# Attention: causal mask of the row maxima moved from TensorE to VectorE, its groups reordered, prologue interleaved

## The diff under test

- The causal mask of the row maxima is no longer added by TensorE. The reduction on VectorE (`tensor_reduce`, one operand) becomes `tensor_tensor_reduce`, which adds a table (zeros, then the triangle of -1e30) and takes the maximum, and writes the sums back over the scores in PSUM. A row is added to the constants for it; `mask_qk_b` goes.
- The 12 groups of a unit come in another order, and those that stand beside the second scores of two heads now belong to one of the other two heads. The wait for a bank moves behind the mask of the second scores.
- The maxima of a unit, 128 x 16, are turned by one transpose into 16 x 128, instead of four into 4 x 512; the two operations that split them work on 128 columns instead of 512.
- Prologue: the maxima of unit 0 start after two projections instead of six, and the other four stand between their groups; the values' matmuls stand between the groups of unit 1. The 24 filling matmuls ahead of step 0 become 10 in the norm's wait, and 16 between groups.
- The loop of VectorE over steps 1 to 12 is written out; those of the other engines stay.

```diff
-MAXIMA = [(r, blocks) for r in range(4) for blocks in ((QT - 2, 0), (QT - 1,), (1,))]
+MAXIMA = [(2, (3,)), (3, (3,)), (0, (3,)), (2, (2, 0)), (0, (2, 0)), (1, (1,)),
+          (3, (2, 0)), (2, (1,)), (1, (3,)), (3, (1,)), (1, (2, 0)), (0, (1,))]
...
-MAX_FIRST = [0, 2, 3, 5, 6, 8, 9, 10]
-MAX_SECOND = {0: 1, 2: 4, 4: 7, 7: 11}
+MAX_FIRST = [0, 2, 3, 4, 6, 8, 9, 10]
+MAX_SECOND = {0: 1, 3: 5, 4: 7, 7: 11}
...
+        CAUSAL = K[:, CONST_AT["zeros"][0]:CONST_AT["mask_qk"][1]]
...
-        mx = sb("mx", [P, 2, QT, 4])
-        nm = sb("nm", [4, 2, SEQ], F32R)
+        mx = sb("mx", [P, 2, 4, QT])
+        nm = sb("nm", [4 * QT, 2, P], F32R)
...
-                        ins = dve.tensor_reduce(mx[:, j % 2, qt, r:r + 1], B[g % 2][:, at:at + P * (qt + 1)], AX, ALU.max)
-                        at += P * (qt + 1)
+                        n = P * (qt + 1)
+                        part = B[g % 2][:, at:at + n]
+                        ins = dve.tensor_tensor_reduce(part, part, CAUSAL[:, SEQ - n:SEQ], 1.0, NEG, ALU.add, ALU.max,
+                                                       mx[:, j % 2, r, qt:qt + 1])
+                        at += n
...
-                max_lo(6, 0, 0)
                 for g in range(NMAX):
                     maxima(1, 1, g)
+                    if g == 1:
+                        max_lo(6, 0, 0)
                 step(0, 0, 0, 7, "abm")
-                with dve.Fori(0, 3) as i:
-                    ch.loop(i, 4)
+                for i in range(3):
...
             def attention(s):
-                norm(s)
+                norm(s, lambda: busy(10, B[2]))
...
-                    for qt in range(QT):
-                        ins = pe.transpose(B[6][0:4, P * qt:P * qt + P], mx[:, j % 2, qt, :], IDENT)
-                    ins.then_inc(s["a_full"], 1)
+                    pe.transpose(B[6][0:4 * QT, 0:P], mx[:, j % 2, :, :].rearrange("p r q -> p (r q)"), IDENT).then_inc(s["a_full"], 1)
...
-                def rows_mask(u, g):
-                    _, blocks = MAXIMA[g]
-                    bank = B[g % 2]
-
-                    pe.wait_ge(s["mx"], NMAX * u + g)
-
-                    at = P * blocks[0]
-                    for n, _ in enumerate(blocks):
-                        pe.matmul(bank[:, at + P * n:at + P * n + P], ident_b[:, :], mask_qk_b[:, :],
-                                  start=(n == 0), stop=False, skip_group_check=True)
...
                 def rows(u, j, g):
-                    rows_mask(u, g)
+
+                    pe.wait_ge(s["mx"], NMAX * u + g)
                     rows_scores(j, g)
...
                     if beside is not None:
-                        rows_scores(*beside)
+                        rows(*beside, MAX_FIRST[x])
...
+                    if beside is not None and x in MAX_SECOND:
+                        rows(*beside, MAX_SECOND[x])
...
-                for n in range(6):
-                    project(n, 0, n // 2, n % 2)
+                for n in range(2):
+                    project(n, 0, 0, n)
                 pe.wait_ge(s["a_free"], 2)
                 for g in range(NMAX):
                     rows(0, 0, g)
-                max_rows(6, 0, 0)
-                for t in range(TILES):
-                    ins = pe.matmul(B[2 + t // 4][:, P * (t % 4):P * (t % 4) + P], xt_tile(t), wv[:, :],
-                                    start=True, stop=True)
-                    if t % 4 == 3:
-                        ins.then_inc(s["v_ps"], 1)
+                    if g < 4:
+                        project(2 + g, 0, 1 + g // 2, g % 2)
+                    else:
+                        busy(1, B[2])
+                pe.wait_ge(s["a_free"], 6)
                 for g in range(NMAX):
                     rows(1, 1, g)
-                busy(24)
+                    if g == 1:
+                        max_rows(6, 0, 0)
+                    if g < 8:
+                        for t in (2 * g, 2 * g + 1):
+                            ins = pe.matmul(B[2 + t // 4][:, P * (t % 4):P * (t % 4) + P], xt_tile(t), wv[:, :],
+                                            start=True, stop=True)
+                        if g % 2:
+                            ins.then_inc(s["v_ps"], 1)
+                    else:
+                        busy(2, B[7])
                 pe.wait_ge(s["v"], 4)
                 step(0, 0, 0, 7, "abm")
```

More of the change, by code:

```diff
@@ L121 @@
 SPLITS = len(SPLIT_ORDER)
-CONST_PARTS = [("ident", P), ("upper", P), ("mask_qk", P), ("mask_kq", P), ("rev", E),
+CONST_PARTS = [("ident", P), ("upper", P), ("zeros", SEQ - P), ("mask_qk", P), ("mask_kq", P), ("rev", E),
                ("q_lo", 1), ("k_lo", 1), ("k_one", 1), ("iota", CAP),
@@ L225, in program @@
         ones_b = sb("ones_b", [P, P], BF16)
-        mask_qk_b = sb("mask_qk_b", [P, P], BF16)
         mask_kq_b = sb("mask_kq_b", [P, P], BF16)
@@ L368, in program @@
         o_all = ei_f[:, 0:TOK].rearrange("p (t c) -> p t c", t=TILES)
-        o_T = over("o_T", "nm", 0, [P, 4 * P], F32)
+        o_T = sb("o_T", [P, 4 * P])
         o_rows = ei_f[:, TOK:2 * TOK].rearrange("p (t c) -> p t c", t=TILES)
@@ L939, in max_hi @@
                         act.wait_ge(s["nm_dma"], 32 * u)
-                    act.activation(nm[:, 0, :], B[6][0:4, :], ACT.Identity, scale=-1.0).then_inc(s["nm_hi"], 1)
+                    act.activation(nm[:, 0, :], B[6][0:4 * QT, 0:P], ACT.Identity, scale=-1.0).then_inc(s["nm_hi"], 1)
                 def step(u, j, base, do):
@@ L1049, in tables @@
                 dve.tensor_copy(upper_b[:, :], const_part("upper"))
-                dve.tensor_copy(mask_qk_b[:, :], const_part("mask_qk"))
                 dve.tensor_copy(mask_kq_b[:, :], const_part("mask_kq")).then_inc(consts_up, 1)
@@ L1378, in max_lo @@
                     dve.wait_ge(s["nm_hi"], u + 1)
-                    dve.scalar_tensor_tensor(nm[:, 1, :], B[6][0:4, :], -1.0, nm[:, 0, :].bitcast(F32),
+                    dve.scalar_tensor_tensor(nm[:, 1, :], B[6][0:4 * QT, 0:P], -1.0, nm[:, 0, :].bitcast(F32),
                                              ALU.mult, ALU.subtract).then_inc(s["nm"], 1)
@@ L1436, in attention @@
                         split(2 + g // 2, 1 + g // 4, 1 + g // 4, g // 2 % 2)
-                max_lo(6, 0, 0)
                 for g in range(NMAX):
                     maxima(1, 1, g)
+                    if g == 1:
+                        max_lo(6, 0, 0)
                 step(0, 0, 0, 7, "abm")
-                with dve.Fori(0, 3) as i:
-                    ch.loop(i, 4)
+                for i in range(3):
                     for n in range(4):
                         step(4 * i + 1 + n, i + (1 + n) // 4, (1 + n) % 4, 10 + 16 * i + 4 * n, "abmo")
-                    ch.end(3)
                 done = TILES - QT
@@ L1571, in give, with norm @@
                 ins.then_inc(prep_ps, 1)
-            def norm(s):
+            def norm(s, fill=None):
                 for t in range(TILES):
+                    if t == TILES - 4 and fill is not None:
+                        fill()
                     pe.wait_ge(ln["xn"], TILES * s["half"] + t + 1)
@@ L1847, in mixture1, with busy @@
                 turn(UNITS1 - 1)
-            def busy(n):
+            def busy(n, bank):
                 for _ in range(n):
-                    pe.matmul(B[7], ident_b[:, :], ident_b[:, :].unsqueeze(1).to_broadcast([P, 4, P]), start=True, stop=True)
+                    pe.matmul(bank, ident_b[:, :], ident_b[:, :].unsqueeze(1).to_broadcast([P, 4, P]), start=True, stop=True)
             def attention(s):
-                norm(s)
+                norm(s, lambda: busy(10, B[2]))
                 pe.wait_ge(prep_sb, len(gives))
@@ L1899, in rows_scores @@
                         ins = pe.matmul(bank[:, at:at + hi_k], qs[j][h, P * qt:P * qt + P],
-                                        ks[j][h, 0:hi_k], start=False, stop=True, skip_group_check=True)
+                                        ks[j][h, 0:hi_k], start=True, stop=True, skip_group_check=True)
                         at += hi_k
@@ L1947, in step @@
                     for x in range(8):
-                        if "b" in do:
-                            rows_mask(u + 2, MAX_FIRST[x])
-                        scores(u, j, x, ((j + 2) % 4, MAX_FIRST[x]) if "b" in do else None)
+                        scores(u, j, x, (u + 2, (j + 2) % 4) if "b" in do else None)
                         if x == 0 and "a" in do:
@@ L1962, in step @@
                             n += 1
-                        if "b" in do and x in MAX_SECOND:
-                            rows(u + 2, (j + 2) % 4, MAX_SECOND[x])
                         if x < 2 and "o" in do:
```

## The program it belongs to

```python
q_lat = jnp.einsum('bqhd,hdl->bhql', q, k_eff)
attn = jnp.einsum('bhql,bkl->bhqk', q_lat, c_kv) / sqrt(hs)
causal = jnp.tril(jnp.ones((T, T), dtype=bool))
attn = jnp.where(causal[None, None], attn, -jnp.inf)
attn = jax.nn.softmax(attn, axis=-1)
y_lat = jnp.einsum('bhqk,bkl->bhql', attn, c_kv)
y = jnp.einsum('bhql,hld->bqhd', y_lat, v_eff).reshape(B, T, C)
...
x = x + _L0_attn_ref(_layernorm(x, axis=-1), ...)
```

## Baseline

| | before |
|---|---|
| time, median (range) | 1224.75 us (1219.59 to 1227.73) |
| profiled execution: its time, its span | 1222.42 us, 1220.6 us |
| PE busy in the span | 983.5 us (81%) |
| DVE busy in the span | 779.6 us (64%) |
| ACT busy in the span | 568.8 us (47%) |
| POOL busy in the span | 468.5 us (38%) |
| maxima on DVE (line 1389) | 256 instructions, 117.7 us busy |

### Profiler output for the unedited kernel

One profiled execution on the slowest core, in us unless ns is written; L12 is line 12 of the kernel. 1 busy time (PEld: TensorE's weight loads), 2 busy tenths in 40 slices (PEclk: granted clock), 3 DMA queues, 4 the chain that ended last, 5 costly groups with the idle time before them and its releaser, 6 DMA issues.

```text
span 1220.6 us, 16538 instructions
## 1 busy us (share of the span) xinstructions
PE 983.5 (81%) x5478; PEld 678.2 (56%) x5478; DVE 779.6 (64%) x1584; ACT 568.8 (47%) x987; POOL 468.5 (38%) x394
## 2 busy tenths in 40 slices
PE   2899988999999989699987769991288758699920
PEld 2466666555555545366667558881166636588810
DVE  5677755466666652767775567773578964767732
ACT  2366643155555554256655638770121215477710
POOL 1155510100000000145555367615578832776245
PEclk8899998699999985699998879996589967899975
DMA  4022310000000002012203034642101120247622
GB/s 135 1 70 70 97 50 1 1 2 3 2 1 1 1 3 70 0 35 70 75 29 95 18 108 128 185 56 60 34 7 20 26 43 9 77 148 154 98 63 66
DMA packets 97720, 64.51 MB, mean 53 GB/s; under 512 B 39888, under 2 KB 82046, under 8 KB 97662
## 3 DMA queue, kind: packets, MB, share of 16 engines
q1 hardware_dynamic: 91774, 51.70, 14.1%
q0 software_dynamic: 5888, 12.07, 6.5%
HBM read 36.74 MB, written 12.06 MB: 40 GB/s over the span
## 4 chain that ended last, share of the span: by engine, by line
PE 54%; DVE 21%; issue 10%; ACT 7%; POOL 5%; DMA 2%; DVEq 1%; SPq 0%; POOLq 0%
PE banks L1899 6%; PE banks L1589 6%; PE banks L1590 5%; PE banks L1591 5%; DVE normed L1166 5%; ACT hid_high L853 5%; POOL y_rows L745 5%; PE banks L1936 4%; PE banks L2032 3%; PE banks L1630 3%; PE banks L1864 3%; PE banks L1888 2%; PE banks L1706 2%; PE banks L1924 2%; DVE wide L1175 2%
## 5 line engine op out<-in xcount | busy, mean ns | idle before, releaser
L1389 DVE TENSOR_REDUCE mx<-banks 128x1 f32<-128x384 f32 (+3 forms) x256 | 117.7, 488 | 82.4 <-PE banks L1899 81.7
L948 ACT ACTIVATE wide<-banks 128x1024 f32<-128x1024 f32 (+3 forms) x128 | 90.1, 704 | 117.3 <-PE banks L1924 117.0
L732 POOL DMA_INDIRECT x_rows<-xn_d,idx_u x120 | 120.9, 1007 | 58.2 <-issue 32.0
L1169 DVE TENSOR_TENSOR hid_low<-normed,hid_high 120x512 fp32r<-120x512 f32 x96 | 92.0, 958 | 67.0 <-ACT hid_high L853 67.0
L1274 DVE TENSOR_TENSOR hid_low<-hid_full,hid_high 128x512 fp32r<-128x512 f32 x120 | 83.2, 693 | 44.7 <-ACT hid_high L892 38.8
L853 ACT ACTIVATE hid_high<-normed 120x512 fp32r<-120x512 f32 x96 | 60.6, 632 | 88.2 <-DVE normed L1166 87.9
L745 POOL DMA_INDIRECT y_rows<-y_d,pos_u x64 | 60.5, 945 | 82.5 <-DMA y_d<-y_turned 63.6
L1899 PE MATMUL banks<-aarena 32*128 32x384 f32 (+3 forms) x256 | 91.2, 396 | 0.0
L1589 PE MATMUL banks<-ei_high,w_high 128*120 (+1 forms) x192 | 80.6, 420 | 5.1 <-DVE ei_low L1146 2.8
L1580 PE MATMUL banks<-consts,normed 128*128 128x128 f32 x96 | 22.0, 401 | 76.0 <-DVE normed L1072 65.0
L890 ACT ACTIVATE hid_full<-banks,be1c 128x512 f32<-128x512 f32 x96 | 67.7, 705 | 26.3 <-PE banks L1591 22.6
(11 more groups left out here) (280 smaller groups left out, 2548.8 us busy)
## 6 DMA issues: line engine op xcount, KB each, us to landing
warena<-in_L_ffn_w_kernel SPq DMA_DIRECT2D x32, 344.0 KB, 3.2
y_d<-y_turned SPq DMA_DIRECT2D x30, 256.0 KB, 3.0
warena<-in_L_ffn_wo_kernel SPq DMA_DIRECT2D x16, 300.0 KB
spare_uh<-u_high SPq DMA_DIRECT2D x14, 256.0 KB, 4.2
spare_ul<-u_low SPq DMA_DIRECT2D x14, 256.0 KB, 4.4
spare_dh<-d_high SPq DMA_DIRECT2D x14, 256.0 KB, 4.6
spare_dl<-d_low SPq DMA_DIRECT2D x14, 256.0 KB, 4.7
u<-in_L_ffn_We SPq DMA_DIRECT2D x1, 2048.0 KB
```

Of the source, the lines that this page charges most:

```text
L732: pool.indirect_dma_start(x_t[:, v % 3, k, :], None, xn_d[:, :], bass.IndirectOffsetOnAxis(ap=idx_u[:, 4 * TILE_ORDER[v] + k:4 * TILE_ORDE ...
L1389: ins = dve.tensor_reduce(mx[:, j % 2, qt, r:r + 1], B[g % 2][:, at:at + P * (qt + 1)], AX, ALU.max)
```

## Expected

The prediction took TensorE to bound the steps of the first attention; 24 us from 14 steps and 10 us from the prologue, together 34 us, gave 1190 us, between 1173 and 1209.

## On the chip

Change in run time: +1.6%.

| | before | changed |
|---|---|---|
| time, median (range) of 10 runs each, side by side | 1225.66 us (1219.12 to 1233.52) | 1244.72 us (1238.59 to 1256.31) |
| changed / before, 95% interval | | 1.0163 (1.0123 to 1.0202) |
| profiled execution: its time, its span | 1222.42 us, 1220.6 us | 1253.81 us, 1252.0 us |
| mean granted clock of TensorE in that execution | 0.873 | 0.821 |

The change makes the kernel 1.6% slower. Its profiled execution is one of the longer ones of the changed kernel, so the traces lie further apart than the medians.

What follows compares the result with a forecast made beforehand.

Steps and rivals of the forecast that it cites:

- 14 steps at the full clock: First attention: each of 14 steps was to shorten by 1.7 us, 24 us in all.
- The size of a step at the full clock: One step of the first attention was put at 12.9 us, with some waits between TensorE and VectorE coming back.
- TensorE's part: TensorE in a step of the first attention, 14.70 us busy before, was to fall to about 12.7 us.
- the price of the masks: Removing 16 mask matmuls from TensorE in each step: 3.6 us of records, about 1.2 us counted on the path.
- VectorE's part: VectorE's work in a step, 9.87 us before, was to become 10.3 to 11.1 us with the two-operand reduction.
- The prologue: Before the steps: values' and filling matmuls leave the chain, maxima start some 2 us earlier, about 4 us lost; 10 us gained.
- The named rival: Steps: the two-operand reduction costs VectorE double, about 17.5 us a step, so about 1254 us; slower by over 1% got 0.08.

## Looking back

### Why the prediction was wrong

The prediction was 1190 us, faster by 3%; measured was 1244.72 us against 1225.66, slower by 1.6%.

**The main cause of the slowdown is TensorE's clock.** The change leaves TensorE with less work and with short waits inside the steps of the first attention, and the chip then grants it 1.2 instead of 2.4 GHz for long stretches. A step takes 19.8 us there instead of 13.97. With ten useless matmuls added to each step of the changed kernel, TensorE has more work and shorter waits, the clock stays at 1.00 through the steps (from 260 to 425 us), and the kernel takes 0.9932 of the time of before instead of 1.0163; the medians are 1220.52 and 1244.72 us. With the prologue of before put back as well it takes 0.9856 (1210.88 us), still 21 us above the forecast. The 14 steps took 204.7 us before, 228.7 in the trace of the changed kernel and 195.0 with the clock held by the added matmuls.

**The step that failed: 14 steps at the full clock.** The prediction took 1.7 us off each of 14 steps, 24 us in all, and priced the half clock only for the start of step 0. It counted on waits coming back between TensorE and VectorE, but gave them no price other than their length, and gave none to the smaller work. Before, TensorE's matmuls waited for nothing from 261 to 440 us, and the clock was 1.00 all that time. After, they wait at up to four places of a step for at most 0.5 us each, and the clock fell at 322 us, after some 30 us at 1.00. The Trainium skill, "TensorE: Matmul & The Clock Gate", section "A second HAM failure mode: psum-queue depth-cycling", tells of a kernel in which "the PE micro-idles between MM groups frequently enough that HAM oscillates" (HAM is its name for what sets the clock). The trace here agrees that the clock goes back and forth with waits this short, with steps of 13.97 and of 19.8 us in turn; no run here shows that the waits themselves do it.

**The size of a step at the full clock was wrong too.** Predicted were 12.9 us, measured 13.97, so a step gained 0.65 us instead of 1.7 (both from the 14.62 us between transposes; from the 14.70 us that the prediction quotes for a step, its 12.9 would be 1.8 less). TensorE's part was nearly right: about 12.7 us of work forecast, 58.40 us busy in 66 us measured, which is 12.4 us a step. So was the price of the masks in it: 1.2 us forecast, and with them alone left out of the kernel before TensorE was busy for 121.37 of 124 us, 13.6 us a step against 14.62. VectorE's part was too high: 10.3 to 11.1 us forecast, 46.97 in 66 us or 9.9 us measured, as before the change. The new operation adds 11 to 51 ns to a maximum (708 against 692 ns for 512 columns, 332 against 281 for 128), and the next instruction starts together with its read-out of 142 ns; the smaller split saves as much (274 ns against 668). What was missed is that neither engine's sum sets the step any more; the hand-overs do. A piece of the chain of waits of the changed kernel at the full clock:

```profile
401.38 0.44 PE banks L1890
401.82 0.02 issue
401.84 0.04 DVE banks L1391
401.88 0.58 issue
402.46 0.14 DVE mx L1391
402.60 0.61 DVE aarena L1374
403.21 0.04 issue
403.26 0.28 PE banks L1873
```

TensorE fills a bank with scores, VectorE reduces it and reads the result out, splits a projection (line 1374), and only then may TensorE put the next transpose into the bank that the projection held. Adding ten matmuls a step to the changed kernel did not move the 13.97 us, so TensorE's work does not set it. Which hand-over does was not tested.

**The prologue lost time where 10 us were to be gained.** The prediction let the values' matmuls (4.45 us before) and the filling ones (7.56 us) leave the chain. They did not. On the chain they now stand between the groups of maxima, each delaying the group behind it, and from about 209 us on at the half clock (0.51 from 208 to 244 us). The values now take up about 9 us of the chain (eight pieces of 0.85 to 1.15 us), and the filling matmuls about 11 (3.16 us, eight of 0.54, four of 0.97). The ten in the norm's wait held up the last transposes, so the first projection came at 204.57 instead of 202.76 us. With the clock held in the steps by added matmuls, the kernel takes 0.9856 of before with the old prologue and 0.9932 with the new, about 9 us more; the transpose in step 0 comes at 248.33 and 256.88 us there. How much of that is the order and how much the half clock was not separated.

**The named rival was another one.** Slower was to come from VectorE's operation costing double. It did not cost that, and with the clock held the same operation goes with steps of 13.97 us against 14.62 before. That the kernel did come out slower does not speak for this rival.

**What the half clock shows of the other parts.** At the half clock TensorE is busy all the time, so the step there measures its work. In the kernel before with only the masks of the row maxima left out (51.00 of 51 us busy) it is 23.22 us; in the changed kernel (41.89 of 42 us busy), with the reordered groups, the single transpose and the mask on VectorE, 19.8. The mask on VectorE takes the same matmuls off TensorE as leaving the masks out, so order and transpose together are worth about 3.4 us at the half clock. At the full clock nothing of that arrives: 13.86 against 13.97 us.

What stays open: whether the waits as such bring the clock down or the smaller amount of work in a step. The filling matmuls change both. Leaving only the masks out of the kernel before speaks against the waits alone: the kernel took 1.0072 of before, its clock fell after a single wait of 0.3 us from 244 to 253 us, and later held at 1.00 through ten steps with one such wait each. Nor did the same waits always bring a fall as soon: the changed kernel kept 1.00 for some 30 us once and from 366 to 432 us another time.

### What to carry to other kernels

Before work is taken from a TensorE that is busy without a gap, ask what it will then wait for, and price the step at the lower clock too: here a step with 1.6 us of idle time in 13.97 (58.40 us busy of 66) took 5.8 us longer when the clock fell. Read the granted clock by stretches, not as a mean over the span, and hold steps of the same clock against each other. If the waits can't be removed, matmuls without use ahead of them can be worth more than the work that was saved (here 1.0163 became 0.9932). In the prologue here they stood on the chain for about 11 us, and the new prologue cost about 9 us in all.

### What the runs showed of the hardware

- At the full clock, waits of no more than 0.5 us, all for VectorE, went before a fall to 0.50 at 322 us, and the same loop of instructions ran ahead of the fall and behind it. With only the masks of the row maxima left out of the kernel before, one wait of 0.3 us in 9 us went before a fall.
- Once low, the clock stayed at 0.50 although TensorE was busy almost without a gap in the records:

```profile
244.50:285.00 40.50, 40.05 (x216) 16.13 (x215) 20.19 (x75) 14.37 (x23) 1.94 (x10) 0.50 0.01 2
```

  That is the changed kernel through its first steps, 40.05 of 40.5 us busy. With ten matmuls added to each step the clock was back within step 0 (0.50 from 215 to 250 us, 1.00 from 260 us).
- A reduction of two operands with a result for each row is two instructions on VectorE: 708, 569, 437 and 332 ns for 512, 384, 256 and 128 columns of PSUM, and 142 ns for the read-out. The next instruction can start with the read-out (both at 395.19 us). The reduction of one operand took 692, 558, 421 and 281 ns.
